# Two-graph hypergraph and diffusion block on eight cores: other orders of the four engines' queues, nine warm-up matmuls on zeros kept

## The chip, the cores and the metric

One Trainium2 chip, all eight cores, each with two of the sixteen graphs and no traffic between cores. The metric is the device time in microseconds of the slowest core. Each core has five engines with queues of their own: PE (TensorE), ACT (ScalarE), DVE (VectorE), POOL (GpSimd) and SP (SyncE, which here only issues DMAs). An instruction waits at the head of its engine's queue until the semaphores it names have reached their values, and everything behind it on that engine waits too.

## The reference, cut to what matters

Each graph has 512 nodes, `x` of 512x256 and an adjacency `adj` of 512x512. Two layers follow each other:

```python
h = maximum(layernorm(x), 0)
H = (adj != 0)                                  # "inc" in the kernel, inct is its transpose
m   = Be * (H.T @ h)                            # Be = 1 / column counts of H
z   = Dn * (H @ (m @ W1.T)) + b1                # the kernel has u = H m first, then z = u W1
r   = layernorm(relu(z)) * gamma + beta
y   = r @ W2.T
x1  = x + h + b2 + Dn * (H @ (Be * (H.T @ y)))  # the products are called g and o
h2  = maximum(layernorm(x1), 0)
T   = adj * exp(leaky_relu(sj + si + ab)), its rows divided by their sums
out = x1 + relu(h2 @ Wk0 + T @ (h2 @ Wk1 + T @ (h2 @ Wk2)) + sum(bk))   # p and v are the products with T
```

Every float32 operand of a large product is split in a high part (`_hi`) and a remainder (`_lo`), so each product is two or three matmuls.

## The kernel before, in words

A tile of 128 rows is numbered t = 0 to 3, a graph b = 0 or 1. All work of a core is written as small functions, one operation each (`m_hi_mm(b, i, t)` is one matmul, `flip_of(i)` one copy), and each engine's queue is a hand-written list of their calls; semaphores do all synchronisation. Nothing reorders the lists, so a call's place in its list is its place on the engine. PE goes through the stages m, u, z, nt (transposes of r), y, g, o for graph 0 with the same stages of graph 1 pushed between them, then xt, y2, row, y10, p and v.

The stages that the text speaks of, of graph 0 at the start:

- SP loads in this order: x of graph 0, four tiles of `adj` of graph 0, `w1_t`, `w2`, `w2_t`, x of graph 1, `adj` of graph 1, and the rest. SP's queue is the same in both kernels.
- PE warms up with `WARM_MATMULS = 9` matmuls on `blank`, a tile of zeros that DVE makes first; then it turns three columns into rows (`row_of_columns`, L921), which ACT copies out (`w_row_of`, `b1_of`, `gam_row_of`).
- `flip(i)` on PE transposes `inc` of graph 0, tile i, into PSUM, and `flip_of(i)` on ACT copies it to `inct` (L529). `m_hi_of(0, t)` on ACT copies and scales a tile of m (L534), `w1_hi_of(d)` rounds half of `w1_t` (L482), for which it waits for the load of `w1_t`.
- `u_hi_mm` is the first matmul of stage u. It needs all four `flip_of` copies, because the u products overwrite the same PSUM banks:

```python
def u_hi_mm(b, d, e):
    if b == 0:
        pe.wait_ge(inct_made[0], TI)
    ...
    pe.wait_ge(m_hi_made, done(b, e))
```

- `mean_of_columns` (L928, PE) turns the mean of the columns of W2 into a row, `mean_row_of` (L510, ACT) copies it out, and its PSUM bank is free for the matmuls `m_hi_mm(1, 0, 2)` and `m_hi_mm(1, 0, 3)` only then (`pe.wait_ge(made_mean_row, 1)`).
- Late in the kernel ACT makes the exponentials (`abs_of` L578, `exp_of` L585, `er_of` L591), and `norm(1, 1, t)` (L469) makes the tiles that `xt_flip(1, 0)` (L848) waits for.

Of the kernel before, what the change touches and what calls it, by code (L numbers as in the profile page):

```python
# [33 lines left out]
def build(nc, x, adj, adj_t, cols, w1_t, w2_t, w2, wv, wk, rest, out):  # L34
# [20 lines left out]
    with ExitStack() as ctx:  # L55
# [230 lines left out]
        def _(pool):  # L286
# [113 lines left out]
            h_lo_of(1, 0)  # L400
            h_lo_of(1, 1)
            for t in range(3):
                centre_w2(t)
            h_lo_of(1, 2)
            centre_w2(3)
# [3 lines left out]
            v_r_of(0)  # L409
            rs_r_of(0)  # L410
# [3 lines left out]
            xh_of(0, 2)  # L414
            xh_of(0, 3)
            skip_of(0, 1)
            g_lo_of(0, 0)
            g_lo_of(0, 1)
            xh_of(1, 0)
            g_lo_of(0, 2)  # L420
            g_lo_of(0, 3)
            skip_of(0, 2)
            skip_of(0, 3)
            skip_of(1, 0)
            xh_of(1, 1)
            xh_of(1, 2)
            wk_lo_of(0)
            v_r_of(1)
            rs_r_of(1)
            xh_of(1, 3)  # L430
# [3 lines left out]
            for t in range(2):  # L434
                g_lo_of(1, t)
                sum_bk(t)
            g_lo_of(1, 2)
            g_lo_of(1, 3)
            for t in range(1, TI):
                skip_of(1, t)  # L440
# [3 lines left out]
            p_lo_of(0, 1)  # L444
            y0_of(0, 0)
            p_lo_of(0, 2)
            p_lo_of(0, 3)
            for t in range(1, TI):
                y0_of(0, t)
            p_lo_of(1, 0)  # L450
            p_lo_of(1, 1)
            y0_of(1, 0)
            p_lo_of(1, 2)
            p_lo_of(1, 3)
            for t in range(1, TI):
                y0_of(1, t)
# [4 lines left out]
        def _(act):  # L461
# [160 lines left out]
            for t in range(3):  # L622
                flip_of(t)
            w1_hi_of(0)
            m_hi_of(0, 0)
            flip_of(3)
            for t in range(1, TI):
                m_hi_of(0, t)
            w1_hi_of(1)
            for t in range(3):  # L630
                scale_w2(t)
            u_hi_of(0, 0)
            dn_sum_of(0)
            dn_sum_of(1)
            u_hi_of(0, 1)
            scale_w2(3)
            for t in range(3):
                norm(0, 1, t, h_f, 3)
            h_hi_of(1, 0)
            h_hi_of(1, 1)  # L640
            mean_row_of()
            h_hi_of(1, 2)
            norm(0, 1, 3, h_f, 3)
            relu_of(0, 0)
            relu_of(0, 1)
            h_hi_of(1, 3)
            relu_of(0, 2)
            relu_of(0, 3)
            nt_hi_of(0, 0)
            nt_hi_of(0, 1)  # L650
            w2_hi_of(0)
            w2_hi_of(1)
            nt_hi_of(0, 2)
            nt_hi_of(0, 3)
            for t in range(3):
                m_hi_of(1, t)
            h_of(2)
            m_hi_of(1, 3)
            for t in range(TI):
                y_hi_of(0, t)  # L660
            c0_of()
            u_hi_of(1, 0)
            u_hi_of(1, 1)
            wk_hi_of()
            h_of(3)
            for t in range(TI):
                g_hi_of(0, t)
            for t in range(3):
                relu_of(1, t)
            nt_hi_of(1, 0)  # L670
            relu_of(1, 3)
            for t in range(1, TI):
                nt_hi_of(1, t)
            for t in range(TI):
                y_hi_of(1, t)
# [3 lines left out]
            g_hi_of(1, 0)  # L679
            g_hi_of(1, 1)  # L680
            xt_hi_of(0, 1)
            y2_hi_of(0, 0)
            g_hi_of(1, 2)
            g_hi_of(1, 3)
            for t in range(1, TI):
                y2_hi_of(0, t)
            for t in range(2):
# [1039 lines left out]
```

## Time and profile before

| what | value |
|---|---|
| median of 3 runs | 114.75 us (114.55 to 114.87) |
| profiled execution | 115.07 us |
| span of its slowest core (4) | 113.2 us |
| spans of the other cores | 112.6 to 112.9 us |
| PE busy on that core | 107.4 us, 95% |
| DVE, ACT, POOL busy | 87.8, 66.3, 56.7 us |

The span runs from the first to the last instruction of the core; the time of an execution has 1.9 us more around it. All times in the views are microseconds from the span's start. A PE row gives the start of the first matmul and the time to the end of the last; ends overlap the next start, so the distance between starts is what a matmul costs.

### The profile page before, as it was taken

The numbers are of one execution on the slowest core, as the hardware profiler recorded it, in microseconds if no ns is written. First come the engines' busy times: TensorE is split into PE (matmuls) and PEld (weight loads), VectorE is DVE, ScalarE is ACT, GpSimd is POOL, SyncE is SP. The second block draws the span as 40 slices with busy tenths as digits, with TensorE's granted clock in tenths as the row PEclk, the third lists the DMA queues.
The fourth block names the chain that finished last, engine by engine and source line by source line (L and its number), as shares of the span: only waits on it lengthen the run. The fifth ranks groups of instructions, "written<-read, shape, count | busy, mean of one in ns | idle before, by whom it ended". The sixth has DMA issues, their size and how long they took to land.

```text
span 113.2 us, 2407 instructions; the slowest of 8 cores (112.6 to 113.2 us)
## 1 busy us (share of the span) xinstructions
PE 107.4 (95%) x762; PEld 100.2 (88%) x762; DVE 87.8 (78%) x268; ACT 66.3 (59%) x140; POOL 56.7 (50%) x85
## 2 busy tenths in 40 slices
PE   6959899999999999999999999999999999999990
PEld 6949777779999898899999999889998999999980
DVE  0498669699997969999995677887589997528392
ACT  5079779499666037585234962989979924312000
POOL 3160396469987002999983199050000007994800
PEclk9999999999999999999999999999999999999999
DMA  2999999998992000000000000000000000000424
GB/s 71 220 263 278 319 330 330 413 220 163 287 316 97 0 0 0 3 6 3 0 0 0 6 0 0 0 0 0 6 0 0 0 0 6 3 0 0 139 93 139
DMA packets 5515, 10.50 MB, mean 93 GB/s; under 512 B 640, under 2 KB 1920, under 8 KB 5376
## 3 DMA queue, kind: packets, MB, share of 16 engines
q1 hardware_dynamic: 5360, 10.36, 30.9%
q8 instruction: 6, 0.10, 0.4%
q14 instruction: 5, 0.04, 0.2%
q10 hardware_dynamic: 144, 0.01, 0.1%
HBM read 9.31 MB, written 1.05 MB: 91 GB/s over the span
## 4 chain that ended last, share of the span: by engine, by line
PE 85%; DMA 8%; SPq 2%; ACT 1%; DVE 1%; issue 0%
PE ps L729 79%; DMA y<-in_w_t 8%; PE ps L806 3%; PE ps L848 2%; SPq L249 2%; PE ps L883 1%; SPq L245 1%; ACT w_hi L482 1%; DVE y L1439 0%; ACT inct L529 0%; DVE xs L1444 0%; ACT r L534 0%; PE ps L937 0%; PE ps L928 0%
## 5 line engine op out<-in xcount | busy, mean ns | idle before, releaser
L729 PE MATMUL ps<-hy_hi,inc 128*128 128x258 f32 (+1 forms) x96 | 25.2, 294 | 1.3 <-DVE inc L1260 1.2
L729 PE MATMUL ps<-hy_lo,inc 128*128 128x256 f32 x96 | 23.6, 280 | 0.0
L729 PE MATMUL ps<-w_hi,r 128*128 128x256 f32 (+1 forms) x96 | 19.6, 322 | 0.0
L729 PEld LDWEIGHTS ps<-hy_hi,inc 128*128 128x128 f32 x96 | 17.4, 189 | 2.4 <-issue 1.9
L729 PE MATMUL ps<-r,inct 128*128 128x256 f32 x96 | 18.5, 284 | 0.0
L729 PEld LDWEIGHTS ps<-hy_lo,inc 128*128 128x128 f32 x96 | 17.2, 189 | 0.4
L729 PE MATMUL ps<-wk_hi,r 128*128 128x258 f32 (+1 forms) x64 | 16.7, 339 | 0.0
L386 POOL TENSOR_TENSOR r<-y,r 128x256 fp32r<-128x256 f32 x8 | 5.9, 753 | 19.8 <-ACT r L600 19.8
L729 PEld LDWEIGHTS ps<-w_hi,r 128*128 128x128 f32 x96 | 13.9, 190 | 1.6 <-ACT r L539 0.4
L729 PEld LDWEIGHTS ps<-r,inct 128*128 128x128 f32 x96 | 14.4, 188 | 0.1
L729 PEld LDWEIGHTS ps<-wk_hi,r 128*128 128x128 f32 x64 | 11.1, 189 | 1.2
L729 PE MATMUL ps<-r,inc 128*128 128x256 f32 x64 | 11.4, 280 | 0.0
L729 PE MATMUL ps<-w_lo,r 128*128 128x256 f32 (+1 forms) x48 | 10.7, 319 | 0.0
L729 PE MATMUL ps<-wk_lo,r 128*128 128x258 f32 (+1 forms) x32 | 10.4, 337 | 0.0
L346 POOL TENSOR_TENSOR xs<-xs,hf 128x256 f32<-128x256 f32 x8 | 5.8, 737 | 8.5 <-ACT hf L498 8.5
L729 PEld LDWEIGHTS ps<-r,inc 128*128 128x128 f32 x64 | 9.8, 188 | 0.0
L1242 DVE BATCH_NORM_STATS2 st_x<-xs 128x6 f32<-128x256 f32 x16 | 6.1, 417 | 4.3 <-DMA xs<-in_x 4.3
L729 PE MATMUL ps<-inct,r 128*128 128x512 f32 x32 | 8.8, 401 | 0.4 <-ACT inct L529 0.4
L729 PE MATMUL ps<-hy_hi,inct 128*128 128x258 f32 x32 | 9.0, 282 | 0.0
L469 ACT ACTIVATE hf<-xs,nb_x,rs_x 128x256 f32<-128x256 f32 x12 | 6.3, 591 | 2.7 <-DVE nb_x L1255 2.7
L361 POOL TENSOR_TENSOR r<-hf,r 128x256 fp32r<-128x256 f32 x8 | 5.8, 744 | 4.1 <-ACT r L563 4.1
L729 PEld LDWEIGHTS ps<-w_lo,r 128*128 128x128 f32 x48 | 7.1, 190 | 0.5
(120 smaller groups left out, 247.4 us busy)
## 6 DMA issues: line engine op xcount, KB each, us to landing
wide<-in_adj SPq DMA_DIRECT2D x8, 256.0 KB, 9.0
adjt<-in_adj_t SPq DMA_DIRECT2D x4, 512.0 KB, 17.0
rest_row<-in_rest SPq DMA_DIRECT2D x1, 1152.5 KB, 16.6
xs<-in_x SPq DMA_DIRECT2D x4, 256.0 KB, 8.0
y<-in_w_t SPq DMA_DIRECT2D x2, 512.0 KB, 10.3
out_dram<-xs SPq DMA_DIRECT2D x8, 128.0 KB, 1.7
y<-in_wk SPq DMA_DIRECT2D x1, 768.0 KB, 18.5
w_n<-in_w SPq DMA_DIRECT2D x1, 512.0 KB, 9.9
```

Source lines behind the costliest of these rows:

```text
L245: sp.dma_start(xs[b][:, 2 * h:2 * h + 2, :].rearrange("p c n -> p (c n)"), x[b, h]).then_inc(ld_x[b][h], 16)
L249: sp.dma_start(adj_f[b][:, t, :], adj[b, t * P:(t + 1) * P]).then_inc(ld_a[b][t], 16)
L346: pool.tensor_tensor(xs[b][:, t, :], xs[b][:, t, :], h_f[b][:, t, :], ALU.add).then_inc(xh_made, 1)
L361: pool.tensor_tensor(g_lo[b][:, t, :], g_f[b][:, t, :], f32(g_hi[b][:, t, :]), ALU.subtract).then_inc(g_lo_made, 1)
L386: pool.tensor_tensor(p_lo[b][:, t, :], y10[b][:, t, 0:D], f32(p_hi[b][:, t, :]), ALU.subtract).then_inc(p_lo_made, 1)
L469: act.activation(dst[b][:, t, :], xs[b][:, t, :], ACT.Relu, bias=nb_x[:, n, b, t:t + 1], scale=rs_x[:, n, b, t:t + 1]).then_inc(xl_made if ...
L482: act.activation(w1_hi[:, d, :], w1_f[:, d, :], ACT.Copy).then_inc(w1_hi_made, 1)
L729: return pe.matmul(dst, stationary, moving, start=first, stop=last, skip_group_check=True)
L806: last = pe.transpose(ps[b][:, bank_of(t), col(c)], r_f[b][:, t, col(c)], ident[:, :])
L848: last = pe.transpose(ps[b][:, h, col(2 * j + d)], xl_f[b][:, 2 * h + j, col(d)], ident[:, :])
L883: last = pe.transpose(ps[b][:, ROW_BANK, col(t)], column, ident[:, :])
L1242: dve.bn_stats(st_x[:, n, b, t, :], xs[b][:, t, :]).then_inc(st_made[n], 1)
```

## The change

The lists of ACT, DVE, PE and POOL are written in another order. No operation is added or taken away and SP's list is the same; the warm-up on `blank` stays with its nine matmuls. The core of the diff, its first parts for ACT, PE and DVE and one late part of ACT:

```diff
 # ACT
-            w_row_of()
             h_hi_first_of(0)
             h_hi_first_of(1)
             b1_of()
+            gam_row_of()
             h_hi_first_of(2)
             h_hi_first_of(3)
-            gam_row_of()
-            h_of(0)
-            h_of(1)
-            for t in range(3):
-                flip_of(t)
+            w_row_of()
+            flip_of(0)
+            flip_of(1)
             w1_hi_of(0)
+            flip_of(2)
             m_hi_of(0, 0)
+            m_hi_of(0, 1)
             flip_of(3)
-            for t in range(1, TI):
-                m_hi_of(0, t)
+            m_hi_of(0, 2)
             w1_hi_of(1)
+            m_hi_of(0, 3)
...
-            for t in range(2):
+            for t in range(3):
                 abs_of(0, t)
-                exp_of(0, t)
-            abs_of(0, 2)
+            exp_of(0, 0)
+            exp_of(0, 1)
             abs_of(0, 3)
+            exp_of(0, 2)
             y10_of(0, 0)
             y10_of(0, 1)
+            er_of(0, 0)
             for t in range(TI):
                 norm(1, 1, t, xl_f, 3)
+            er_of(0, 1)
+            exp_of(0, 3)
             xt_hi_of(1, 0)
-            exp_of(0, 2)
             xt_hi_of(1, 1)
 # DVE
-            cnt_of(0, 0)
-            be_of(0, 0)
+            dn_terms_of(0, 2)
             dn_terms_of(0, 3)
...
             u_lo_of(0, 0)
-            means_of(0, 1, 0, 4)
-            mean_of_w2(0)
-            dn_safe_of(0)
+            inc_of(1, 0)
             mean_of_w2(1)
             shift_of(0, 1, 0, 4)
+            inc_of(1, 1)
+            inc_of(1, 2)
+            dn_safe_of(0)
+            inc_of(1, 3)
             dn_inv_of(0)
             u_lo_of(0, 1)
```

On ACT the first rows after the table load move like this; `w1_hi<-y10_0` is the rounding of `w1_t`, `inct_0<-ps_1` a flip copy, `r2_0<-ps_0,be` a copy of m. Before:

```order
L487 ACTIVATE w_row_0<-ps_1 128x512
L476 ACTIVATE hy_hi_0<-hf_0,rs_x 128x256 x2
L515 ACTIVATE b1_row<-ps_1 128x512
L476 ACTIVATE hy_hi_0<-hf_0,rs_x 128x256 x2
L520 ACTIVATE gam_row<-ps_1 128x512
L498 ACTIVATE hf_0<-hf_0,rs_x 128x256 x2
L529 ACTIVATE inct_0<-ps_1 128x4x128 x3
L482 ACTIVATE w1_hi<-y10_0 128x512
L534 ACTIVATE r2_0<-ps_0,be 128x256
L529 ACTIVATE inct_0<-ps_1 128x4x128
L534 ACTIVATE r2_0<-ps_0,be 128x256 x3
L482 ACTIVATE w1_hi<-y10_0 128x512
```

The same place in the changed kernel:

```order
L472 ACTIVATE hy_hi_0<-hf_0,rs_x 128x256 x2
L511 ACTIVATE b1_row<-ps_1 128x512
L516 ACTIVATE gam_row<-ps_1 128x512
L472 ACTIVATE hy_hi_0<-hf_0,rs_x 128x256 x2
L483 ACTIVATE w_row_0<-ps_1 128x512
L525 ACTIVATE inct_0<-ps_1 128x4x128 x2
L478 ACTIVATE w1_hi<-y10_0 128x512
L525 ACTIVATE inct_0<-ps_1 128x4x128
L530 ACTIVATE r2_0<-ps_0,be 128x256 x2
L525 ACTIVATE inct_0<-ps_1 128x4x128
L530 ACTIVATE r2_0<-ps_0,be 128x256
L478 ACTIVATE w1_hi<-y10_0 128x512
```

Between the rounding of `w1_t` and the fourth flip copy there stood one copy of m; now there stand the third flip copy and two copies of m.

On PE, the end of stage z of graph 0 (`w1_hi` and `w1_lo` against `r1_0`), the transposes of the mean (`mean_c`) and the first matmuls of stage m of graph 1 (`inc_1`). Before:

```order
L729 MATMUL ps_0<-w1_hi,r1_0 128x512
L729 MATMUL ps_0<-w1_lo,r1_0 128x512
L729 MATMUL ps_0<-w1_hi,r1_0 128x512 x2
L928 MATMUL ps_1<-ident,mean_c 128x128 x2
L729 MATMUL ps_0<-w1_hi,r1_0 128x512 x2
L729 MATMUL ps_0<-w1_lo,r1_0 128x512
L729 MATMUL ps_0<-w1_hi,r1_0 128x512
L729 MATMUL ps_1<-hy_hi_1,inc_1 128x258 x2
L729 MATMUL ps_1<-hy_lo_1,inc_1 128x256
L729 MATMUL ps_1<-hy_hi_1,inc_1 128x258 x3
L729 MATMUL ps_1<-hy_lo_1,inc_1 128x256
L729 MATMUL ps_1<-hy_hi_1,inc_1 128x258
```

The same place in the changed kernel:

```order
L925 MATMUL ps_1<-ident,mean_c 128x128 x2
L726 MATMUL ps_0<-w1_hi,r1_0 128x512
L726 MATMUL ps_0<-w1_lo,r1_0 128x512
L726 MATMUL ps_0<-w1_hi,r1_0 128x512 x3
L726 MATMUL ps_0<-w1_lo,r1_0 128x512
L726 MATMUL ps_0<-w1_hi,r1_0 128x512 x2
L726 MATMUL ps_1<-hy_hi_1,inc_1 128x258
L726 MATMUL ps_1<-hy_lo_1,inc_1 128x256
L726 MATMUL ps_1<-hy_hi_1,inc_1 128x258
L726 MATMUL ps_0<-w1_hi,r1_0 128x512
L726 MATMUL ps_0<-w1_lo,r1_0 128x512
L726 MATMUL ps_0<-w1_hi,r1_0 128x512
```

The mean's two transposes stand earlier, and the first matmuls of graph 1 that follow write other columns of m and stand between the last matmuls of z.

## Rows read from the trace of the kernel before

**Rows 1.** The page, busy time by engine and the chain that ended last.

```profile
PE 107.4 (95%) x762; PEld 100.2 (88%) x762; DVE 87.8 (78%) x268; ACT 66.3 (59%) x140; POOL 56.7 (50%) x85
...
PE 85%; DMA 8%; SPq 2%; ACT 1%; DVE 1%; issue 0%
```

**Rows 2.** Spans and granted clock of three of the cores.

```profile
core 3: 112.9 us, clock 1.000
core 4: 113.2 us, clock 1.000
...
core 7: 112.6 us, clock 1.000
```

**Rows 3.** Timeline of PE, core 4, stages u and z: start us, us, what.

```profile
14.10 4.02 PE L729 MATMUL ps<-inct,r 128*128 128x512 f32 x16 [0.42 <-ACT inct L529]
18.08 0.50 PE L729 MATMUL ps<-w_hi,r 128*128 128x512 f32 x1
...
23.78 0.39 PE L729 MATMUL ps<-w_hi,r 128*128 128x512 f32 x1
24.22 0.56 PE L729 MATMUL ps<-hy_hi,inc 128*128 128x258 f32 x2
```

**Rows 4.** Chain that ended last, in order of time, core 4: start us, us.

```profile
3.52 9.03 DMA y<-in_w_t
...
13.57 0.49 ACT inct L529
```

**Rows 5.** Timeline of ACT, core 4, the flip copies and what stands between.

```profile
10.37 1.55 ACT L529 ACTIVATE inct<-ps 128x512 fp32r<-128x512 f32 x3
12.57 0.63 ACT L482 ACTIVATE w_hi<-y 128x512 fp32r<-128x512 f32 x1 [0.65 <-DMA y<-in_w_t]
13.11 0.46 ACT L534 ACTIVATE r<-ps,be 128x256 fp32r<-128x256 f32 x1
13.47 0.59 ACT L529 ACTIVATE inct<-ps 128x512 fp32r<-128x512 f32 x1
13.94 1.20 ACT L534 ACTIVATE r<-ps,be 128x256 fp32r<-128x256 f32 x3
```

**Rows 6.** Timeline of ACT and PE, core 3, the same place.

```profile
12.24 0.63 ACT L482 ACTIVATE w_hi<-y 128x512 fp32r<-128x512 f32 x1 [0.48 <-DMA y<-in_w_t]
...
13.77 4.03 PE L729 MATMUL ps<-inct,r 128*128 128x512 f32 x16
```

**Rows 7.** Timeline of ACT and PE, core 7, the same place.

```profile
11.52 0.63 ACT L482 ACTIVATE w_hi<-y 128x512 fp32r<-128x512 f32 x1
...
13.36 3.88 PE L729 MATMUL ps<-inct,r 128*128 128x512 f32 x16
```

**Rows 8.** Busy time from 24.2 us on: us, then busy us and instructions.

```profile
24.20:112.00 87.80, 85.93 (x642) 81.92 (x642) 71.13 (x206) 49.57 (x103) 46.26 (x64) 1.00 0.15 43
```

**Rows 9.** Timelines of ACT and DVE, core 4, what stage z waits for.

```profile
23.72 0.36 ACT L510 ACTIVATE mean_row<-ps 128x256 f32<-128x256 f32 x1
...
18.16 0.68 DVE L1335 TENSOR_TENSOR r<-ps,r 128x512 fp32r<-128x512 f32 x1
...
21.41 0.16 DVE L1255 SCALAR_TENSOR_TENSOR nb_x<-mv_x,rs_x 128x4 f32<-128x4 f32 x1 [0.96 <-POOL rs_x L308]
...
22.23 1.42 DVE L1260 TENSOR_SCALAR inc<-wide 128x512 fp32r<-128x512 f32 x4
```

**Rows 10.** Groups of ACT instructions: busy us, mean ns, idle before.

```profile
L585 ACT ACTIVATE wide<-wide,sj_mid 128x512 f32<-128x512 f32 x8 | 5.7, 720 | 0.1
...
L591 ACT ACTIVATE er<-si,ln_eps 128x2 f32<-128x2 f32 x4 | 1.2, 295 | 0.0
```

**Rows 11.** Timelines of ACT and PE, core 4, ahead of xt_flip(1, 0).

```profile
74.58 1.08 ACT L596 ACTIVATE y<-ps 128x512 f32<-128x512 f32 x2
76.15 2.08 ACT L469 ACTIVATE hf<-xs,nb_x,rs_x 128x256 f32<-128x256 f32 x4 [0.48 <-DVE nb_x L1255]
...
77.53 0.60 PE L848 MATMUL ps<-ident,hf 128*128 128x128 f32 x4
```

More of the change, by code:

```diff
@@ L1110, in _ @@
[L1110 to L1122 removed]
+            m_lo_mm(1, 2, 2)
+            m_hi_mm(1, 3, 1)
+            for t in range(2, TI):
+                m_hi_mm(1, t, 0)
+                m_lo_mm(1, t, 0)
@@ new lines, in _ @@
+            m_lo_mm(1, 3, 1)
+            for t in range(2, TI):
+                m_hi_mm(1, 3, t)
+                m_lo_mm(1, 3, t)
+            nt_mm(0, 3)
+            for t in range(TI):
+                y_mm(0, t)
+                y_w2_lo(0, t)
+            for t in range(TI):
+                u_hi_mm(1, 0, t)
+            for t in range(TI):
+                u_hi_mm(1, 1, t)
+            for t in range(TI):
+                u_lo_mm(1, 0, t)
+            for t in range(TI):
+                u_lo_mm(1, 1, t)
@@ new lines, in _ @@
+            for t in range(2):
+                g_mm(0, t, 0)
+                g_mm(0, t, 1)
+            g_mm(0, 0, 2)
+            g_mm(0, 1, 2)
+            for t in range(3):
+                g_mm(0, 2, t)
+            for t in range(3):
+                g_mm(0, t, 3)
+            c0_of_columns()
+            for t in range(TI):
+                g_mm(0, 3, t)
+            z_hi_mm(1, 0, 0)
+            z_hi_mm(1, 1, 0)
+            z_lo_mm(1, 0, 0)
+            z_lo_mm(1, 1, 0)
+            z_hi_mm(1, 0, 1)
@@ new lines, in _ @@
+            z_hi_mm(1, 1, 1)
+            z_lo_mm(1, 0, 1)
+            z_lo_mm(1, 1, 1)
+            for t in range(2):
+                z_hi_mm(1, 2, t)
+                z_lo_mm(1, 2, t)
+            for t in range(2):
+                z_hi_mm(1, 3, t)
+                z_lo_mm(1, 3, t)
+            for t in range(TI):
+                o_mm(0, 0, t)
+            for t in range(TI):
+                o_mm(0, 1, t)
+            for t in range(TI):
+                nt_mm(1, t)
+            for t in range(TI):
+                o_mm(0, 2, t)
@@ L1123, in _ @@
+            for t in range(TI):
+                o_mm(0, 3, t)
+            for t in range(TI):
+                y_mm(1, t)
+                y_w2_lo(1, t)
             for t in range(2):
@@ L1156, in _ @@
                 o_mm(1, 2, t)
-            o_mm(1, 3, 2)
-            o_mm(1, 3, 3)
+            for t in range(TI):
+                o_mm(1, 3, t)
             for t in range(TI):
@@ new lines, in _ @@
+            for t in range(TI):
+                p_mm(1, t, 2)
+            for t in range(TI):
+                p_mm(1, t, 3)
+            for t in range(TI):
+                v_mm(0, 0, t)
+            for t in range(TI):
+                v_mm(0, 1, t)
+            for t in range(TI):
+                v_mm(0, 2, t)
+            for t in range(TI):
+                v_mm(0, 3, t)
+            for t in range(TI):
+                v_mm(1, 0, t)
+            for t in range(TI):
+                v_mm(1, 1, t)
@@ L1230, in _ @@
+            for t in range(TI):
+                v_mm(1, 2, t)
             for t in range(TI):
@@ L1637, in _ @@
-            a_lo_of(1, 1)
-            a_lo_of(1, 2)
             rit_of(0, 0)
             ri_of(0, 0)
+            for t in range(1, TI):
+                y2_lo_of(1, t)
+            p_of(0, 0)
             rit_of(0, 1)
+            a_of(1, 0)
+            a_of(1, 1)
+            ri_of(0, 1)
+            for t in range(2):
+                a_hi_of(1, t)
+                a_lo_of(1, t)
+            a_of(1, 2)
+            a_hi_of(1, 2)
+            rit_of(0, 2)
+            rit_of(0, 3)
             a_of(1, 3)
-            ri_of(0, 1)
```

593 lines of the change are left out of this document (229 added, 364 removed).

## The prediction

> **What bounds the kernel now.** I read the spans of the cores first, then the page's busy shares and its chain, then the waits of PE piece by piece in its timeline. The spans lie between 112.6 and 113.2 us at a full granted clock, and core 4, the longest, is the one profiled [rows 2]. On it PE is busy for 95% of the span and has 85% of the chain that ended last; the next entry is a DMA with 8% [rows 1]. So the kernel is bound by one engine's queue after a start that is bound by a load. How full the queue is shows best from 24.2 us on: PE is busy for 85.93 of 87.80 us [rows 8], and the last 1.8 us of that window belong to the end, when PE is done and DVE and the last store finish. Behind 24.2 us there is nothing to win by another order, only something to lose, since the number of matmuls stays the same.
>
> Ahead of 24.2 us two places of the order show. First, stage u starts at 14.10 us after 0.42 us of idle, released by the fourth flip copy of ACT [rows 3]. The chain tells what stands behind that copy: the load of `w1_t`, under way from 3.52 us for 9.03 us, and then ACT's work up to the copy, which starts at 13.57 us in the chain's count [rows 4]. ACT itself sat idle 0.65 us for that load, with three flip copies behind it and the fourth ahead [rows 5]. Second, the last matmul of z starts at 23.78 us, one of this shape costs 0.23 us (18.08 us to 23.78 us holds 23 of them and two short transposes, so 0.25 at most, and 0.23 in the stream), and the first of the next stage starts at 24.22 us [rows 3], so PE stood still for about 0.21 us. It waited for the copy of the mean's row, which ACT ran from 23.72 us for 0.36 us [rows 9].
>
> **The change, part by part.** *The start of ACT.* Distances of starts give what an ACT instruction costs in a stream: three flip copies take 1.55 us and the last of them 0.59, so one costs 0.48; three copies of m take 1.20 us with 0.47 for the last, so one costs 0.36; the rounding of `w1_t` costs 13.11 - 12.57 = 0.54 [rows 5]. Before, between the load and the fourth flip copy's end stood the rounding, one copy of m and the flip: 0.54 + 0.36 + 0.59 = 1.49 us, which gives 12.57 + 1.49 = 14.06 and the start of u at 14.10. Now a third flip copy and a second copy of m stand there too: 1.49 + 0.48 + 0.36 = 2.33 us, so u starts at 14.94, **0.84 us later**. SP's list is the same and no load is issued earlier, so the load ends where it did. What ACT no longer does ahead of the load (two `h_of` and one flip copy) only makes its idle time longer. The calls of `w_row_of` and `gam_row_of` change places in time in which ACT waits anyway, and the flips that need them come later on PE.
>
> The queue behind: the other copies of m follow at 14.80 and, behind the second rounding, at 15.7 us. PE needs them for its fifth to eighth u matmul, 0.24 us each, and the last not before 16.4 us. I find no second wait in u. Core 3 shows the same picture, with the load's wait in ACT at 12.24 us and u at 13.77 [rows 6]; by the same sum u starts there at 12.24 + 2.33 + 0.04 = 14.61, also 0.84 later. On core 7 the load did not hold ACT up: rounding at 11.52 and u at 13.36 [rows 7], which is 1.84 instead of 1.53 behind, so PE's own work set the start. There the sum gives 13.89, 0.53 later at most, and less if the load was in earlier than the rounding shows. The cores with a held-up ACT are also the ones with the longest spans (112.9 and 113.2 against 112.6, [rows 2]), and the slowest core is the metric. The term's bounds are 0.3 and 0.84; I take 0.7, nearer to the late cores.
>
> A page prices such an instruction too. The Trainium skill, page "ScalarE: Activation LUTs", section "Rules for kernel authors", budgets about 0.3 us for an ACTIVATE plus 0.83 ns an element, so 0.72 us for a flip copy and 0.51 for a copy of m. By it the term would be 1.24 us instead of 0.84; the trace's 0.48 and 0.36 are start distances of this very code.
>
> *The end of z.* The two transposes of the mean came behind 20 of z's 24 matmuls and come behind 12 now. With z starting 3.98 us behind u, at 18.92, they run at about 21.8 us and the copy can be done by 22.8, while the first matmul that needs it comes behind 23 matmuls of z, at about 24.8. The wait of 0.21 us goes. What could be late next is `u_lo_of(0, 1)` on DVE, because the four `inc` copies of graph 1 were moved ahead of it. The scale's shift ran at 21.41 us [rows 9]; the copies cost 1.42 us for four; the earlier `u_lo_of` of 0.68 us no longer stands ahead of the means that lead to the shift. So the shift is due at about 20.9, three copies and two small ones follow, and the remainder of 0.68 us ends at 22.8. PE asks for it behind 18 matmuls and two transposes, at 18.92 + 18 x 0.24 + 0.1 = 23.3. This holds with 0.5 us to spare. The term is **-0.21**; its bounds are -0.3 and 0, the latter if this spare time is eaten.
>
> *The middle.* From stage m of graph 1 to y10 I followed every first use of a tile. The products now go tile by tile (`o_mm(0, 0, t)` for all t) and the copies lie one to two microseconds ahead of their use, so the term is 0. The cover is the same number of other matmuls in between; where it is gone, the cost is one DVE or ACT operation, about 0.5 us.
>
> *Late.* `xt_flip(1, 0)` ran at 77.53 us. Two norms that it needs were started at 76.15 us behind 0.48 us of idle, and are done at 77.24: one norm costs 0.5 us in the stream and ends 0.59 us behind its start [rows 11]. So there was 0.3 us to spare in the norms and 0.48 ahead of them. Now one more exponential (0.72) and a small `er_of` (0.3) stand ahead of the norms [rows 10]. ACT was free at 74.58 + 1.08 = 75.66 us [rows 11]; with 1.02 more and everything 0.6 us later, the norms start at 77.3 and are done at 78.4, and PE asks at 78.13. That is a wait of up to 0.25 us, less what the new order of the others saves; bounds 0 and 0.3, I take 0.1.
>
> **The sum.** 0.84 - 0.21 + 0.10 = +0.73 us on core 4, so 115.07 + 0.73 = 115.80 for the profiled execution. That execution is 0.3 us above the median of the runs shown, with the latest load of the three cores compared, so for the median I go by the smaller first term: 0.7 - 0.2 + 0.1 = +0.6, and **115.35 us**.
>
> **The rivals.** *The delay is given back* (0.20). On all cores the first term is 0.4 to 0.5, as on core 7, and the gap at z's end returns 0.2 to 0.3: 114.75 + 0.2 = 114.95. For it speaks that the load comes at other times on other cores [rows 5 to 7], so it may come early on all of them in a run; against it that the slowest core counts.
>
> *The load comes early and the change wins* (0.10). If `w1_t` is in at least 0.85 us before ACT reaches its rounding, ACT does not wait, the copies moved ahead of the fourth flip are free, and only the end of z counts, together with the touches of 0.1 us between flips and matmuls at the start: -0.3, so 114.45. It decides at a load that is in by about 10.7 us; all the rows show is that it was in by 11.52 on core 7 [rows 7], while cores 3 and 4 waited for it [rows 5, 6].
>
> *ACT is late for the second layer* (0.12). If the exponential and `er_of` find no idle time ahead of the norms, 1.02 us shows and the first term comes on top: 115.35 + 0.9 = 116.25. Against it stands the 0.48 us of idle time of [rows 11].
>
> *Copies do not overlap* (0.05). If behind the load each ACT instruction held the engine for its full length, the two extra ones would cost 0.59 + 0.47 = 1.06 instead of 0.84: 115.55. The page named above would have 1.24 and so 115.75. The starts in [rows 5] speak against it.
>
> The forecast itself, 115.1 to 115.7 us, has 0.53.
>
> **How the numbers follow.** About 0.3%, 0.35 us here, is what a measurement of this kernel can tell from no change: below 114.4 is faster, above 115.1 slower. Slower takes the forecast's 0.53 less a little of its lower edge, and the two rivals of 0.12 and 0.05: 0.66. Same takes the rival of 0.20, that edge and half of the winning rival, which lies on the border: 0.26. Faster has 0.08. The range of eight in ten leaves out the winning rival's lower half and the upper half of the late one: 114.6 to 116.1; the forecast's own is 115.1 to 115.7.
>
> **What the profile of the changed kernel would show.** PE's timeline should have u start 2.3 to 2.4 us behind the rounding of `w1_t` on every core where ACT idles for the load, with an idle of about 1 us ahead of it, released by the flip copy. The copy of the mean's row should be done more than a microsecond ahead of its use, and there should be no gap between z and m of graph 1. `xt_flip(1, 0)` should wait 0 to 0.3 us for a norm, and the window from there to the end should be full as before. Wrong would be: u within 0.3 us of where it was, a new idle of PE above 0.3 us behind 25 us, or a last v matmul that ends earlier than before.

## The result, and the profile after

The changed kernel takes 115.28 us (median of 16 runs, 114.77 to 116.86) against 114.72 us for the kernel before (16 runs on the same chip). The ratio is 1.0037, 95% interval 1.002 to 1.0053: slower, by 0.42 us. The medians are over all 16 runs; ratios, mean spans and shares of long cores are over the fast runs alone (14 of the 16 of the changed kernel), leaving out runs over 1.5% above the fastest of their kernel. The forecast was 115.35 us.

The size was right, in part by luck. The account of where it comes from was half wrong: the new start, whose term carried the sum, costs nothing that can be measured when it stands alone, and most of the loss goes when three entries of VectorE's queue behind it are moved. Just how those entries cost the time is shown only in part.

The page of the changed kernel, of its slowest core, 2, has the same picture as [rows 1]. PE has a little more busy time, and the chain that ended last runs from a tile of `adj` instead of `w_t`:

```profile
PE 108.3 (96%) x762; PEld 101.3 (89%) x762; DVE 90.6 (80%) x268; ACT 65.8 (58%) x140; POOL 58.3 (52%) x85
...
PE 87%; DMA 6%; DVE 2%; SPq 1%; issue 1%; DVEq 0%
```

First the start, ACT's timeline on core 4 (start us, us, what), which answers to [rows 5]:

```profile
11.57 0.63 ACT L478 ACTIVATE w_hi<-y 128x512 fp32r<-128x512 f32 x1 [0.94 <-DMA y<-in_w_t]
12.11 0.58 ACT L525 ACTIVATE inct<-ps 128x512 fp32r<-128x512 f32 x1
12.59 0.83 ACT L530 ACTIVATE r<-ps,be 128x256 fp32r<-128x256 f32 x2
13.30 0.61 ACT L525 ACTIVATE inct<-ps 128x512 fp32r<-128x512 f32 x1
```

And PE's timeline on the same core, which answers to [rows 3]:

```profile
13.96 4.00 PE L726 MATMUL ps<-inct,r 128*128 128x512 f32 x16
17.79 0.42 PE L726 MATMUL ps<-w_hi,r 128*128 128x512 f32 x1
...
20.54 0.38 PE L925 MATMUL ps<-ident,mean_c 128*128 128x128 f32 x2
...
21.91 0.39 PE L726 MATMUL ps<-w_lo,r 128*128 128x512 f32 x1
22.34 0.73 PE L726 MATMUL ps<-w_hi,r 128*128 128x512 f32 x2
22.90 0.28 PE L726 MATMUL ps<-hy_hi,inc 128*128 128x258 f32 x1
```

The start goes as forecast on this core: u begins 2.39 us behind the rounding. The load ended a microsecond earlier here than in the profiled execution of before (11.57 against 12.57), so u begins at 13.96 instead of the 14.94 of my sum. The mean's transposes are early and no copy of its row is waited for. But there is a new gap inside z: the matmul before starts at 21.91 us, one costs 0.23, and the next starts at 22.34, so PE stood still for 0.2 us. It is the first that uses the residue `u_lo_of(0, 1)`. Here is VectorE's queue on core 4, where before's is in [rows 9]:

```profile
20.38 0.17 DVE L1201 SCALAR_TENSOR_TENSOR nb_x<-mv_x,rs_x 128x4 f32<-128x4 f32 x1 [0.96 <-POOL rs_x L308]
20.46 0.76 DVE L1206 TENSOR_SCALAR inc<-wide 128x512 fp32r<-128x512 f32 x2
21.13 0.16 DVE L1266 TENSOR_SCALAR dn_t<-dn_t 128x4 f32<-128x4 f32 x1
21.20 0.42 DVE L1206 TENSOR_SCALAR inc<-wide 128x512 fp32r<-128x512 f32 x1
21.54 0.17 DVE L1271 RECIPROCAL dn_t<-dn_t 128x4 f32<-128x4 f32 x1
21.62 0.66 DVE L1281 TENSOR_TENSOR r<-ps,r 128x512 fp32r<-128x512 f32 x1
22.20 0.27 DVE L1276 SCALAR_TENSOR_TENSOR dn<-dn_t 128x4 f32<-128x4 f32 x1
```

The residue is the entry at 21.62. Ahead of it stand the shift, which waited 0.96 us for POOL, and three copies of `adj` tiles. This is the only core of the eight on which z waited for it. On the others the residue was ready 0.26 to 0.99 us before z asked. The difference is one operation of POOL, `rs`, for which the shift waits: it took 1.87 us on core 4 and 1.01 to 1.27 us on the seven others. Core 4, then core 3:

```profile
18.40 1.87 POOL L308 TENSOR_TENSOR rs_x<-v_x,minus_half 128x4 f32<-128x4 f32 x1
...
18.15 1.27 POOL L308 TENSOR_TENSOR rs_x<-v_x,minus_half 128x4 f32<-128x4 f32 x1
```

One profile of each is not enough to size this. The mean span of the eight cores is 112.79 us in the profiled execution of before, but 112.57 us over its timed runs beside the first experiments (28 runs, 224 spans); for the changed kernel the two are 112.76 and 112.82. The two profiles end together only because that of before is a long one. So the table below uses the profiles for places (mean over the cores) and all timed spans for time. "Long" is the share of core spans over 113.3 us; the metric is the slowest of eight cores, so it counts.

| kernel | u starts | u to the last v matmul | mean span | long | ratio to before, 95% interval |
|---|---|---|---|---|---|
| before | 13.58 | 95.96 | 112.57 | 2% | 1 |
| changed | 14.13 | 95.45 | 112.82 | 10% | 1.0037 (1.002 to 1.0053) |
| start_old_rest_new | 13.54 | 96.33 | 113.17 | 25% | 1.0045 (1.0023 to 1.0067) |
| start_new_rest_old | 13.98 | 95.34 | 112.64 | 6% | 1.0008 (0.9986 to 1.003) |
| act_start_only | 14.16 | 95.69 | 113.51 | 50% | 1.01 (1.0068 to 1.0132) |
| mean_early_only | 13.72 | 95.63 | 112.55 | 1% | 0.9995 (0.9975 to 1.0014) |
| after_ulo_early | 13.95 | 95.70 | 112.69 | 7% | 1.0025 (1.0001 to 1.0048) |
| before_w1_late | 13.46 | 95.74 | 112.55 | 1% | 0.9997 (0.9972 to 1.0023) |
| act_start_w1_late | 14.20 | 96.14 | 113.59 | 81% | 1.0097 (1.0066 to 1.0129) |
| after_w1_late | 13.90 | 97.19 | 114.27 | 100% | 1.0152 (1.0116 to 1.0187) |
| before_x_early | 13.76 | 95.61 | 112.52 | 11% | 1.0036 (1.0003 to 1.0069) |
| after_ulo_inc | 13.89 | 95.38 | 112.63 | 1% | 1.0008 (0.9994 to 1.0022) |
| before_three | 13.58 | 95.83 | 112.63 | 4% | 1.0012 (0.9982 to 1.0041) |
| old_start_fixed_rest | 13.48 | 96.09 | 112.82 | 6% | 1.0025 (1.0005 to 1.0045) |

For act_start_only the two columns of places leave out core 6, and for old_start_fixed_rest u's start leaves out core 0, where everything was held up by 3 us or more. The experiments came in four sets, each timed beside its own runs of the kernel before, whose mean span was 112.52 to 112.57 us, with 1% to 3% of the spans long.

### The profile page after: what moved, and what is told of

It reads as the page before. It is cut to its first block, busy times and chain, and to the rows that moved or that the text cites. A ratio compares the mean times of both kernels' runs of the same rounds, so it can differ in the third digit from the quotient of the medians.

```text
span 113.2 us, 2406 instructions; the slowest of 8 cores (112.2 to 113.2 us)
## 1 busy us (share of the span) xinstructions
PE 108.3 (96%) x762; PEld 101.3 (89%) x762; DVE 90.6 (80%) x268; ACT 65.8 (58%) x140; POOL 58.3 (52%) x85
## 3 DMA queue, kind: packets, MB, share of 16 engines
HBM read 9.31 MB, written 1.05 MB: 92 GB/s over the span
## 4 chain that ended last, share of the span: by engine, by line
PE 87%; DMA 6%; DVE 2%; SPq 1%; issue 1%; DVEq 0%
PE ps L726 81%; DMA wide<-in_adj 6%; PE ps L803 3%; PE ps L845 2%; PE ps L758 1%; PE ps L880 1%; SPq L249 1%; SPq L245 1%; DVE hy_lo L1223 1%; DVE y L1385 0%; DVE xs L1390 0%; DVE inc L1206 0%; PE ps L934 0%; PE ps L925 0%; DVEq L1222 0%
## 5 line engine op out<-in xcount | busy, mean ns | idle before, releaser
L726 PE MATMUL ps<-hy_lo,inc 128*128 128x256 f32 x96 | 24.7, 286 | 0.0
L726 PEld LDWEIGHTS ps<-hy_lo,inc 128*128 128x128 f32 x96 | 17.8, 189 | 0.4 <-DVE hy_lo L1223 0.2
L726 PE MATMUL ps<-r,inct 128*128 128x256 f32 x96 | 17.3, 281 | 0.0
L726 PEld LDWEIGHTS ps<-r,inct 128*128 128x128 f32 x96 | 13.9, 188 | 0.1
L726 PE MATMUL ps<-w_lo,r 128*128 128x256 f32 (+1 forms) x48 | 11.4, 319 | 0.0
L726 PE MATMUL ps<-inct,r 128*128 128x512 f32 x32 | 7.9, 398 | 0.0
L726 PEld LDWEIGHTS ps<-inct,r 128*128 128x128 f32 x32 | 5.9, 188 | 1.3
L596 ACT ACTIVATE r<-y 128x256 fp32r<-128x256 f32 x8 | 3.2, 416 | 6.7 <-DVE y L1379 6.7
```

The source lines that it names most:

```text
L596: act.activation(p_hi[b][:, t, :], y10[b][:, t, 0:D], ACT.Copy).then_inc(p_hi_made, 1)
L726: return pe.matmul(dst, stationary, moving, start=first, stop=last, skip_group_check=True)
```

## The experiments

**Halves of the change.** The lists were cut on each engine ahead of the first u matmul: the start of one kernel, the rest of the other. (In start_old_rest_new `mean_of_w2(0)` had to go to the end of VectorE's start.)

```diff
 start_old_rest_new          start_new_rest_old
 PE, ACT, DVE, POOL          PE, ACT, DVE, POOL
-start of before             -start of before
+start of before             +start of changed
-rest of before              -rest of before
+rest of changed             +rest of before
```

> The kernel before up to the first u matmul of graph 0, then the changed orders. Theory: the change loses at the start (u begins 0.55 us later in the mean over the cores) and wins 0.5 us between z and the first xt transposes, so this hybrid should be the fastest yet: 0.4 to 0.6 us under the kernel before, 114.2 us, with u at 13.2 to 14.1 us and the stretch from u to the end of PE at 95.4 us. Rival: the later part only looks faster because u came late and gave the copies time; then the stretch from u to the end stays at 95.9 us or more and the time is that of the kernel before.

> The changed orders up to the first u matmul of graph 0, then those of before. Theory: the loss at the start alone, 0.5 us and more over the kernel before, 115.2 to 115.7 us, with 96 us from u to the end of PE. Rival (the later copies profit from a late u): the stretch from u to the end shrinks to 95.5 us and the time is within 0.2 us of the kernel before.

Measured: 115.40 us (1.0045) with the old start and the new rest, 114.85 us (1.0008) with the new start and the old rest. That is the reverse of what was expected. The new start does begin u 0.4 us later, and the time does not show it. The reason is to be seen at the end of z. ScalarE's list there is the old one, so the copy of the mean's row stands behind three norms and two roundings of graph 1, and these wait for VectorE's shift and not for u. In the kernel before PE waited 0.21 us for that copy [rows 9]. In start_new_rest_old it is done before z ends, and PE goes on without a gap on all eight cores. ACT and PE, core 0:

```profile
23.02 0.36 ACT L518 ACTIVATE mean_row<-ps 128x256 f32<-128x256 f32 x1
...
23.38 0.39 PE L763 MATMUL ps<-w_hi,r 128*128 128x512 f32 x1
23.61 0.40 PE L763 MATMUL ps<-hy_hi,inc 128*128 128x258 f32 x2
```

With the old start the new rest does cost. PE's timeline on core 3 of start_old_rest_new shows where, a wait that seven of its cores have:

```profile
21.67 0.40 PE L763 MATMUL ps<-w_lo,r 128*128 128x512 f32 x1
22.47 0.72 PE L763 MATMUL ps<-w_hi,r 128*128 128x512 f32 x2 [0.41 <-DVE r L1403]
```

and POOL's and VectorE's timelines there, with the sum for `mean_of_w2(0)` and the residue:

```profile
15.05 1.30 POOL L340 TENSOR_TENSOR w_lo<-y,w_hi 128x512 fp32r<-128x512 f32 x1
...
15.43 1.46 DVE L1381 SCALAR_TENSOR_TENSOR terms_b<-w_n,gam_row 128x512 f32<-128x512 f32 x1
...
21.76 0.66 DVE L1403 TENSOR_TENSOR r<-ps,r 128x512 fp32r<-128x512 f32 x1
```

With u early, z asks for the residue at 21.9 us; VectorE has it at 22.4. Part of this lateness is the hybrid's own: the sum stands here between the copies of m and the sums of x, where neither kernel has it, and takes 1.46 us on seven cores, while it takes 0.69 us where POOL leaves it alone (see the last section). The last experiment below takes it out again.

**Single parts.** ACT's new start alone, and the mean's early transposes alone:

```diff
 act_start_only, ScalarE            mean_early_only, TensorE
-w_row_of()                          z_lo(0, 3, 0)
 h_hi_first_of(0)                   +mean_of_columns()
...                                  z_hi(0, 1, 1)
+w_row_of()                         ...
 flip_of(0)                          z_lo(0, 1, 1)
 flip_of(1)                         -mean_of_columns()
+w1_hi_of(0)
 flip_of(2)
-w1_hi_of(0)
 m_hi_of(0, 0)
+m_hi_of(0, 1)
 flip_of(3)
-m_hi_of(0, 1)
...
```

> The kernel before with only ACT's queue in the changed order up to the third scale_w2; PE, DVE and POOL as before. Theory of the prediction: the rounding of w1_t, now ahead of two flip copies and two copies of m instead of one each, is all of the loss at the start, so u begins 0.5 to 0.84 us later and the time is 0.4 to 0.7 us over the kernel before. Rival: the loss comes from DVE and PE, which now wait for the second adj tile ahead of other work; then u begins within 0.2 us of before.

> The kernel before with one move: the two transposes of the mean stand behind 11 of the 24 z matmuls instead of 20. The wait of 0.21 us ahead of stage m of graph 1 should go, and nothing else: 0.2 us under the kernel before, first m matmul of graph 1 0.2 us earlier. Rival: the first m matmul then waits for h_hi or inc of graph 1 instead and nothing is won; or the gain is 0.5 us, if this wait is all that the changed orders return.

The early transposes are worth nothing that can be measured (114.75 us, 0.9995; the mean span is 112.55 against 112.57). They did not take the wait away either. PE stands still for 0.23 to 0.38 us ahead of the first m matmul of graph 1 on all eight cores, since the copy of the mean's row kept its place on ACT, behind the norms. ACT and PE, core 1:

```profile
22.77 0.36 ACT L510 ACTIVATE mean_row<-ps 128x256 f32<-128x256 f32 x1
...
23.27 0.49 PE L729 MATMUL ps<-hy_hi,inc 128*128 128x258 f32 x2 [0.17 <-ACT mean_row L510]
```

The transposes were done by 20.2 us. So this kernel is no test of what the wait is worth, only of where the transposes stand. In the changed kernel the copy also stands earlier on ACT, behind two norms and one rounding.

ACT's start alone costs 1% (116.11 us), more than the whole change. Its timed spans fall into two groups, near 112.9 and near 114 us, and seven of the eight profiled cores are in the lower one, so the profile does not show what makes the upper. That stays open.

**The rounding put behind the flips**, in the kernel before, in act_start_only and in the changed kernel. The edit, for the changed kernel:

```diff
 flip_of(1)
-w1_hi_of(0)
 flip_of(2)
 m_hi_of(0, 0)
 m_hi_of(0, 1)
 flip_of(3)
+w1_hi_of(0)
 m_hi_of(0, 2)
```

> The kernel before with one ScalarE entry moved: w1_hi_of(0) from its place behind the first flip copies and m_hi copies to behind flip_of(3), so that all the copies that PE waits for are out before the rounding waits for its load. Prediction's theory (the start of u sets the end): u starts 0 to 0.3 us earlier on the cores whose load is late, 0 on the others, and the time falls by up to 0.3 us. Absorption theory (the end of stage z waits for x of graph 1, its sums, the shift and the norms, which come at a fixed time): u may start earlier but PE's waits at the end of z grow by as much; the time is within 0.1 us of before, and u to end is over 95.96 us.

> The kernel act_start_only (the kernel before with ScalarE's new order up to u's first copies) with w1_hi_of(0) moved behind flip_of(3) again. Prediction's theory (the rounding's place ahead of the flip and m_hi copies is what costs): the 1% falls away, 114.7 to 115.0. Rival (the 1% comes from ScalarE's new start against VectorE's and POOL's old one elsewhere, or from a disturbed set of runs): it stays at 115.6 to 116.2.

> The changed kernel with ScalarE's w1_hi_of(0) moved behind flip_of(3), all else as changed. Prediction's theory (delay of u by the rounding is 0.5 to 0.7 us of the sum): u starts 0.4 us earlier in the mean over cores (13.7 from 14.13) and the time falls to 114.9 or below. Absorption theory: u starts earlier, but u_lo_of(0, 1) and the norms of graph 1 don't, so PE waits at z_lo and at the first m matmul of graph 1 instead; u to end grows from 95.45 to about 95.8 and the time stays at 115.2 to 115.4.

Stage z's first matmul waits for both residues of `w1` (`w1_lo_made`), which POOL makes behind the rounding. That is why none of the three kernels is a clean test of u's start.

Before: 114.92 us, 0.9997, no effect, though u starts 0.12 us earlier in the mean. But the second residue now ends at 17.59 us on core 0 and z starts at 17.68, 4.06 us behind u in the mean, where the kernel before has 3.86.

act_start_w1_late: still 1% (115.94 us). Here u is no earlier at all, 14.20 us against 14.16 in act_start_only, since a second copy of m now stands ahead of the fourth flip copy and waits 0.56 us for VectorE's `be` on all eight cores. And z starts 4.44 us behind u instead of 3.83, again at the end of the second residue. ACT, POOL and PE of core 0:

```profile
13.19 0.47 ACT L534 ACTIVATE r<-ps,be 128x256 fp32r<-128x256 f32 x1 [0.56 <-DVE be L1314]
...
17.24 1.30 POOL L340 TENSOR_TENSOR w_lo<-y,w_hi 128x512 fp32r<-128x512 f32 x1
...
18.64 0.47 PE L755 MATMUL ps<-w_hi,r 128*128 128x512 f32 x1
```

So the 1% is there with the rounding at either place, but for reasons that need not be the same.

The changed kernel: 116.53 us, 1.2 us *slower* than with the rounding early, where I had expected 114.9 or 115.3. Neither theory had this. ACT, POOL and PE of core 4:

```profile
13.87 0.62 ACT L478 ACTIVATE w_hi<-y 128x512 fp32r<-128x512 f32 x1
...
14.57 1.75 POOL L340 TENSOR_TENSOR w_lo<-y,w_hi 128x512 fp32r<-128x512 f32 x1 [7.06 <-ACT w_hi L478]
...
17.53 1.29 POOL L340 TENSOR_TENSOR w_lo<-y,w_hi 128x512 fp32r<-128x512 f32 x1
...
15.88 2.57 PE L751 MATMUL ps<-inct,r 128*128 128x512 f32 x10 [0.18 <-ACT r L530]
18.92 0.47 PE L751 MATMUL ps<-w_hi,r 128*128 128x512 f32 x1 [0.47 <-issue]
```

POOL's residues take 1.29 to 1.75 us each, with a product of 1.29 us between. With the rounding at 13.87 the second residue ends at 18.82 and z starts at 18.92, which is 4.90 us behind u against 3.83 in the changed kernel; u to the end grows by 1.7 us in all, and the rest of it was not followed up. In the changed kernel the rounding at 11.57 lets POOL be done at 16.5, well ahead of z at 17.79. So the early rounding buys something that my sum left out: I had it only in ACT's queue, as work ahead of the flips.

**VectorE's queue, mended in two steps.** First the residue ahead of the shift, then also two `inc` copies behind `dn_of(0)`:

```diff
 after_ulo_early             after_ulo_inc
 u_lo_of(0, 0)                u_lo_of(0, 0)
 inc_of(1, 0)                 inc_of(1, 0)
 mean_of_w2(1)                mean_of_w2(1)
+u_lo_of(0, 1)               +u_lo_of(0, 1)
 shift_of(0, 1, 0, 4)         shift_of(0, 1, 0, 4)
 inc_of(1, 1)                 inc_of(1, 1)
 inc_of(1, 2)                -inc_of(1, 2)
 dn_safe_of(0)                dn_safe_of(0)
 inc_of(1, 3)                -inc_of(1, 3)
 dn_inv_of(0)                 dn_inv_of(0)
-u_lo_of(0, 1)               -u_lo_of(0, 1)
 dn_of(0)                     dn_of(0)
                             +inc_of(1, 2)
                             +inc_of(1, 3)
```

> The changed kernel with one VectorE entry moved: u_lo_of(0, 1) stands ahead of shift_of(0, 1, 0, 4), behind mean_of_w2(1), so it no longer stands behind the entry that waits for POOL's rs. Theory A (part of what the change costs is this residue, which arrives when z_lo(0, 0, 1) asks for it or later on some cores): no PE wait for r behind VectorE at L763's z_lo is left on any core, the median falls by 0.1 to 0.25 us against the changed kernel's 115.28, to about 115.1, and fewer cores are over 113.3 us. Theory B (the residue's wait is too small, the cost is PE's later start of u): u_lo ends earlier but the time stays within 0.1 us of 115.28. Theory C (VectorE's work ahead of the shift only moves the lateness): the shift, and with it the norms and the mean, come 0.2 to 0.5 us later, and PE waits at the first m matmul of graph 1 instead, 115.3 to 115.5.

> The kernel after_ulo_early with VectorE's inc_of(1, 2) and inc_of(1, 3) behind dn_of(0), about where the kernel before has them, so that a late tile of adj of graph 1 no longer holds the norms dn and stage z's results (core 0 of after_ulo_early waited 2.34 us there and PE 1.42 us behind it). Theory A (these early copies are the rest of the loss, by the cores whose tile is late): the distribution over cores comes back to that of before (90th percentile 112.9 to 113.0 us from 113.2, median 112.5), time within 0.1 us of before. Theory B (a PE order with graph 1's m matmuls early needs the tiles then anyway): PE waits for the tile itself, the long cores stay, 115.0 to 115.1 us.

The first step gives 115.06 us (1.0025): in the expected direction, but its interval overlaps that of the changed kernel, and 7% of the cores are still long. No core of its profile waits for the residue (one did in the changed kernel's), and it shows what is left. VectorE and PE on core 0:

```profile
23.32 0.62 DVE L1206 TENSOR_SCALAR inc<-wide 128x512 fp32r<-128x512 f32 x1 [2.34 <-DMA wide<-in_adj]
23.86 0.17 DVE L1271 RECIPROCAL dn_t<-dn_t 128x4 f32<-128x4 f32 x1
24.06 0.39 DVE L1276 SCALAR_TENSOR_TENSOR dn<-dn_t 128x4 f32<-128x4 f32 x1
24.56 2.07 DVE L1288 SCALAR_TENSOR_TENSOR wide<-ps,dn,b_row 128x512 f32<-128x512 f32 x3
...
26.02 0.66 PE L803 MATMUL ps<-ident,wide 128*128 128x128 f32 x4 [1.42 <-ACT wide L545]
```

The last `adj` tile of graph 1 came 2.34 us late on this core. Its copy stands ahead of the norms `dn`, which need nothing of it, so stage z's results and the transposes behind them wait too. u to the end is 97.5 us on this core, where most have 95.4.

The second step gives 114.88 us, 1.0008 (0.9994 to 1.0022), and 1% of the cores are long, as in the kernel before. VectorE on core 0:

```profile
19.26 0.69 DVE L1281 TENSOR_TENSOR r<-ps,r 128x512 fp32r<-128x512 f32 x1
19.86 0.15 DVE L1201 SCALAR_TENSOR_TENSOR nb_x<-mv_x,rs_x 128x4 f32<-128x4 f32 x1
19.93 0.42 DVE L1206 TENSOR_SCALAR inc<-wide 128x512 fp32r<-128x512 f32 x1
20.27 0.16 DVE L1266 TENSOR_SCALAR dn_t<-dn_t 128x4 f32<-128x4 f32 x1
...
20.68 0.16 DVE L1276 SCALAR_TENSOR_TENSOR dn<-dn_t 128x4 f32<-128x4 f32 x1
20.75 0.76 DVE L1206 TENSOR_SCALAR inc<-wide 128x512 fp32r<-128x512 f32 x2
```

The residue now runs in time in which VectorE had waited for POOL, so the shift is no later, and `dn` starts at 20.68 us, where the changed kernel had it at 22.00 on this core. Three moved entries on VectorE take back 0.29% of the 0.37%, although u still starts 0.3 us later than before.

**Is u's start free?** If the end of z waits for x of graph 1 (sums, POOL's `rs`, shift, norms), u's start is free within limits. Three kernels ask this, the first of them with a load moved in SP's list:

```diff
 before_x_early, SP                    before_three
-dma w                                 before_x_early, and:
 dma w2_t                              w1_hi_of(0) behind flip_of(3)
 load_x(1, 0)                          mean_of_columns() behind z_lo(0, 3, 0)
 load_x(1, 1)
+dma w                                 old_start_fixed_rest
 load_adj(1, 0)                        start_old_rest_new, VectorE:
                                       mean_of_w2(0) behind u_lo_of(0, 0)
                                       u_lo_of(0, 1) ahead of shift_of
                                       inc_of(1, 0) behind shift_of
                                       inc_of(1, 2), (1, 3) behind dn_of(0)
```

> The kernel before with one load moved in SP's queue: w (512 KB, wanted at 19 us) is issued behind both loads of x of graph 1 instead of ahead of them, so x of graph 1 should land 1 to 1.6 us earlier. Chain theory (the end of stage z in the kernel before is set by x of graph 1, its sums, POOL's rs, the shift and the norms on ScalarE, whenever u starts): the shift comes 0.6 to 1 us earlier than at 20.6 to 21.4 us, PE's waits from u to the last z are gone, u to end falls from 95.96 to 95.4 to 95.6 us and the time by 0.3 to 0.5 us, to about 114.4. Prediction's theory (the start of u and the wait for the mean row set it, the mean row's wait stands behind the norms by order alone): the time falls by up to 0.2 us. Rival (another load takes the place: w or adj of graph 1 late): DVE idles at mean_of_w2(0) or at inc_of(1, 0) instead, no change or slower.

> The kernel before with three edits: w1_hi_of(0) behind flip_of(3) on ScalarE, mean_of_columns() behind z_lo(0, 3, 0) on TensorE, w loaded behind x of graph 1. Chain theory: the chain of x of graph 1 is 0.6 to 1 us earlier and the mean row waits for nothing, so the earlier start of u counts: u at 13.5, u to end 95.3 to 95.5, the time 114.1 to 114.5 us. If the mean's early place and the load are worth nothing together as they were apart: the same as before_x_early.

> The kernel start_old_rest_new with VectorE mended at three places: mean_of_w2(0) behind u_lo_of(0, 0) instead of ahead of the sums of x of graph 1; u_lo_of(0, 1) ahead of the shift; inc_of(1, 0) behind the shift, inc_of(1, 2) and inc_of(1, 3) behind dn_of(0). If the early start of u (13.5 us) is worth what it is early once nothing behind it waits, u to end is 95.4 to 95.6 us and the time 114.3 to 114.6 us, below both kernels. If the chain from x of graph 1 (its sums at 16.0 to 16.8 us, the shift near 20.3, the first norm and its rounding on ScalarE) binds the first m matmul of graph 1 in the changed kernel's matrix order, PE waits for it and u to end is 95.8 to 96.1: the time is then that of the kernel before, 114.6 to 114.9. Above 115.0 would say that the changed rest costs something else too.

before_x_early: the chain moves earlier on the cores without trouble, though by less than the 0.6 to 1 us expected. VectorE, core 0: the sums follow the copies of m with no wait, and the shift is at 20.25, where the kernel before has 20.62 on this core and 21.41 on core 4 [rows 9].

```profile
15.38 1.39 DVE L1242 BATCH_NORM_STATS2 st_x<-xs 128x6 f32<-128x256 f32 x4
...
20.25 0.16 DVE L1255 SCALAR_TENSOR_TENSOR nb_x<-mv_x,rs_x 128x4 f32<-128x4 f32 x1 [0.96 <-POOL rs_x L308]
```

u to the end falls by 0.35 us and the middle core by 0.1 (112.4 from 112.5), but the kernel is slower (115.37 us, 1.0036) where 114.4 was expected, since 11% of the cores are long. The profile shows one such core, core 3, ACT and then PE:

```profile
13.22 0.63 ACT L482 ACTIVATE w_hi<-y 128x512 fp32r<-128x512 f32 x1 [1.55 <-DMA y<-in_w_t]
...
14.75 3.56 PE L729 MATMUL ps<-inct,r 128*128 128x512 f32 x14 [1.19 <-ACT inct L529]
```

There `w1_t`, whose place in the list is the same, came late, and u started a microsecond behind the mean. Whether the moved load caused it or it was one of the late loads that every kernel has now and then, one profile doesn't tell; eleven long cores in a hundred against one in its set's runs of before suggests that the edit has a part in it. before_three has no gain either (114.99 us, 1.0012): it has the late rounding too, so z starts 4.04 to 4.09 us behind u on all its cores, right behind POOL's second residue of `w1`, and u to the end is 95.83. It says nothing on an early u by itself.

old_start_fixed_rest is the most direct test. u starts at 13.4 us on most cores, VectorE has the residue early, and PE waits for something else. Core 3, VectorE, ACT and PE:

```profile
20.07 0.16 DVE L1323 SCALAR_TENSOR_TENSOR nb_x<-mv_x,rs_x 128x4 f32<-128x4 f32 x1
...
20.26 0.60 ACT L477 ACTIVATE hf<-xs,nb_x,rs_x 128x256 f32<-128x256 f32 x1 [1.46 <-DVE nb_x L1323]
20.90 0.42 ACT L532 ACTIVATE hy_hi<-hf 128x256 fp32r<-128x256 f32 x1
...
21.88 0.28 PE L763 MATMUL ps<-hy_hi,inc 128*128 128x258 f32 x1
22.38 0.39 PE L763 MATMUL ps<-hy_lo,inc 128*128 128x256 f32 x1 [0.22 <-POOL hy_lo L322]
```

PE comes to graph 1 at 21.9 us, and shift, norm, rounding and POOL's residue have not ended until 22.3. ACT itself sat idle 1.46 us for the shift. u to the end is 96.09 us, inside the 95.8 to 96.1 that the chain theory gave. Against after_ulo_inc, the same rest with the new start, u is 0.41 us earlier and u to the end 0.71 us longer. So what u gains at its start is lost 8 us later, and more. The waits that the views show on PE there, 0.2 to 0.4 us on four cores, are not all of the 0.71, and the time, 115.2 us (1.0025), is above that theory's 114.6 to 114.9. This remainder stays open.

## Why the prediction was right in its number and wrong in its account

*What bounds the kernel*: right. PE has 87% of the chain, and no PE wait behind 25 us shows in the profile of the changed kernel.

*The start of ACT, +0.84 (0.7 taken)*: the sum over ACT's instructions holds where it applies. On five of the eight cores u starts 2.38 us behind the rounding (2.37 by the sum), and ACT waited 0.63 to 1.89 us for the load on all eight. On the three others u starts 2.65 to 2.9 us behind, since PE's own work on graph 0 ends no earlier there, and the idle of about 1 us that I expected ahead of u is 0.44 us at most. In the mean over the cores u starts 0.55 us later. But as a term of the sum it is mis-sized: start_new_rest_old has this start and costs 0.0008 (-0.0014 to 0.003), at most 0.35 us, with 0.07 us in the mean span. The step that fails is the silent one from "u starts later" to "the end is later". In the kernel before VectorE's sums of x of graph 1 waited 0.31 to 1.05 us for its load on seven of eight cores, and the shift, the norms and the copy of the mean's row hang on them. A start later by about that much only uses up these waits. In the changed kernel the sums wait for x on one core only; elsewhere they follow the copies of m at once. So the free part is spent, and the chain then moves with the start. I had its times in front of me in [rows 9] and used them only to date VectorE's entries. This is shown for the start of all four engines together; ACT's start alone costs 1% for a reason that stays open.

The rounding's early place has a use that I left out, too: after_w1_late shows 1.2 us of loss when POOL gets it late. And "I find no second wait in u" holds where the rounding stands early; with it late, PE waited inside u.

The rule of the Trainium skill that I set beside this term (page "ScalarE: Activation LUTs", section "Rules for kernel authors"), 0.72 and 0.51 us for the two copies, is stated for an ACTIVATE whose bias is a pointer to one value a partition. A flip copy has no such operand, so the rule was the wrong one for it, and the starts do not bear the figures out: they lie 0.48 and 0.36 us apart here too (12.11 to 12.59; 12.59 to 13.30 for two).

*The end of z, -0.21*: the gap there is gone on every core of the changed kernel. But I put it down to the place of the transposes, and it was the place of the copy on ACT: with the transposes alone moved the gap stays, 0.23 to 0.38 us. A later u closes it as well (start_new_rest_old), so it can't be counted as a gain beside a full term for the later u. What the copy's new place is worth by itself no run shows.

The spare time of the residue held on seven cores, 0.26 to 0.99 us, and failed on core 4, where it ended at 22.28 us and z asked at 17.79 + 4.35 = 22.14. I had both times later, 22.8 and 23.3: z came 3.83 us behind u and not 3.98, and the load was in early. What I left out is that an operation of POOL ahead of the shift can take 0.6 us longer on one core, and that an `inc` copy, which I counted as small work ahead of the residue, is also a wait for a load. That moving these entries gives time back is shown by the times; both together are worth 0.29% (1.0037 to 1.0008; the intervals, 1.002 to 1.0053 and 0.9994 to 1.0022, overlap by 0.0002, so the difference, with both half widths added in squares, is 0.07% to 0.51%). The single step of the residue, 1.0025, isn't told apart from either. The one profile of the changed kernel does not show the loss: its cores end with those of before.

*The middle, 0*: no wait shows there in the profile. *Late, +0.10*: from the first transposes of xt of graph 0 to the end it is 47.15 us against 47.08 on every core. That is 0.07 us, near the size, but PE shows no wait for a norm, which was the mechanism; the extra exponential found room.

*The number*: +0.6 us was added up from +0.7 for a start that is worth 0.35 at most, -0.2 for a wait that the late u closes anyway, and +0.1. The measured +0.42 comes mostly from entries that the sum had at nothing, so it was luck that the sum came near. Of the signs of being wrong, two showed on core 4 itself: u was within 0.3 us of where it was (13.96 against 14.10, since the load came early), and the last v matmul ended earlier, at 109.64 against 110.15 us. In the mean over the cores it ended at 109.58 against 109.54. And the chances do not add up as described: the named parts give 0.29 for same and 0.05 for faster, where I wrote 0.26 and 0.08.

*The rivals*: "the delay is given back" (0.20, at 114.95) describes the new start alone, 114.85, though its first term was 0.4 and the gap's return 0.2 to 0.3. "Copies do not overlap" and "ACT is late for the second layer" are out. The rival that comes nearest, that the `inc` copies and the shift make VectorE's residue and `dn` late, stood in my text only as a bound of a gain (-0.21 to 0), not as a loss.

## What to carry to other kernels

A spare time that is read on one core holds for that core: here it was 0.26 to 0.99 us on seven cores, and gone on the eighth. Before a delay goes into the sum, look for the next place where the bound engine meets a chain that does not depend on it; up to that chain's idle time the delay is free, and an earlier start is worth nothing too. When an entry waits for a copy, ask what stands ahead of the copy in its own queue before its source is moved: the transposes of the mean were moved and the wait stayed. A short copy of a loaded tile is a wait for that load for all that stands behind it in the queue, and on eight cores the slowest one finds it: keep such copies behind work that needs nothing of them.

## What the runs showed of the hardware

The same load can be late on one core only, by 1.5 us and more, in several of these kernels: 2.34 us for one `adj` tile on core 0 of after_ulo_early, 1.55 us for `w_t` on core 3 of before_x_early, in both at a granted clock of 1.00. So each kernel's median over runs holds some of this, and the share of long cores tells more of an order's risk than the profile of one execution.

VectorE's sum over 128x512 for `mean_of_w2` takes 0.65 to 0.69 us when POOL is idle as it starts, but up to 1.78 us when it starts well inside a 128x512 operation of POOL. Then it ends 0.53 to 0.56 us behind the end of that operation, in every kernel in which the two met. In start_old_rest_new POOL's ran from 15.05 to 16.35 us on core 3 and the sum from 15.43 to 16.89. In the changed kernel on core 4 POOL's product ended at 14.82 and the sum ran from 14.30 to 15.37. On its cores 5 and 7, where POOL's product had just ended, the sum took 0.69 us. It did so too behind POOL's short operations on 128x4 tiles, such as `rs` at 18.40 us on core 4.
